# Overflow rows picked from a TensorE ramp, adjacency row sums on TensorE, cutoff polynomial in pairs

**Trace summary.** The page is one execution under the profiler, slowest core; times in us unless marked ns, Lnnn a source line. Parts: engine busy times, 40 slices in busy tenths (PEclk is TensorE's granted clock), DMA queues, the critical chain, the costliest instruction groups (busy, mean ns, idle before and its releaser), DMA issues.

```text
span 444.8 us, 11290 instructions
## 1 busy us (share of the span) xinstructions
PE 384.3 (86%) x3022; PEld 340.6 (77%) x3054; DVE 393.5 (88%) x1773; ACT 320.5 (72%) x811; POOL 278.8 (63%) x710
## 2 busy tenths in 40 slices
PE   3589999899999999999999999999899998998832
PEld 2368888888888888888888888888788888887821
DVE  5858899999999999999999999999999999997632
ACT  2455777778778877778778787777788777887442
POOL 0375746766776666667766766767666667677500
PEclk9869999999999999999999999999999999999965
DMA  5110012221112122111112212111112212100000
GB/s 172 48 48 14 2 49 60 60 62 45 31 47 62 60 61 60 60 62 31 31 60 62 60 60 61 61 51 28 44 60 61 60 62 72 38 25 24 14 13 26
DMA packets 23537, 22.33 MB, mean 50 GB/s; under 512 B 2608, under 2 KB 23344, under 8 KB 23472
## 3 DMA queue, kind: packets, MB, share of 16 engines
q1 hardware_dynamic: 23472, 21.58, 16.3%
HBM read 17.38 MB, written 4.19 MB: 49 GB/s over the span
## 4 chain that ended last, share of the span: by engine, by line
POOLq 32%; issue 30%; POOL 29%; PE 4%; DVE 1%; ACT 1%; DMA 1%; DVEq 0%; SPq 0%; ACTq 0%
POOL OH L332 22%; POOLq L376 9%; POOLq L374 8%; POOLq L388 5%; POOLq L371 5%; POOLq L378 2%; POOL XB L355 2%; POOLq L380 2%; POOL RC L381 2%; POOL live L370 2%; PE AG L921 1%; PE H L921 1%; POOL usq L369 1%; PE Wb L921 1%; PE M L921 1%
## 5 line engine op out<-in xcount | busy, mean ns | idle before, releaser
L921 PE MATMUL AG<-OH,P 128*128 128x128 f32 x768 | 109.3, 279 | 5.7 <-POOL OH L332 5.7
L921 PEld LDWEIGHTS Wb<-packed,S 128*128 128x128 f32 x768 | 102.0, 193 | 3.4
L921 PE MATMUL Wb<-packed,S 128*128 128x128 f32 x768 | 101.9, 276 | 1.8 <-issue 0.2
L332 POOL TENSOR_SCALAR OH<-KEY,SV,RC 128x128 f32<-128x128 f32 x128 | 103.3, 816 | 0.0
L921 PEld LDWEIGHTS AG<-OH,P 128*128 128x128 f32 x768 | 95.7, 192 | 7.0 <-issue 6.9
L332 DVE TENSOR_SCALAR OH<-KEY,SV,RC 128x128 f32<-128x128 f32 x192 | 71.1, 372 | 3.5 <-DVE st L565 0.5
L671 DVE TENSOR_TENSOR P<-Wb,YT 128x512 f32<-128x512 f32 x96 | 65.4, 681 | 5.6 <-PE Wb L921 5.5
L365 POOL TENSOR_TENSOR Z<-V,X 128x256 f32<-128x256 f32 x32 | 23.2, 725 | 67.3 <-DVE V L592 67.3
L377 POOL TENSOR_SCALAR acc<-acc 128x12 f32<-128x12 f32 x160 | 34.3, 214 | 25.7 <-issue 25.7
L375 POOL TENSOR_TENSOR acc<-acc,usq 128x12 f32<-128x12 f32 x160 | 35.0, 219 | 24.2 <-issue 1.1
L516 ACT ACTIVATE S<-E 128x1536 f32<-128x1536 f32 x32 | 47.5, 1485 | 0.0
(11 more groups left out here) (128 smaller groups left out, 912.2 us busy)
## 6 DMA issues: line engine op xcount, KB each, us to landing
ADJ<-in_adjT SPq DMA_DIRECT2D x32, 128.0 KB, 2.1
XT<-in_xT SPq DMA_DIRECT2D x32, 128.0 KB, 2.6
X<-in_x SPq DMA_DIRECT2D x32, 128.0 KB, 2.2
ADN<-in_adj SPq DMA_DIRECT2D x32, 128.0 KB, 2.3
result<-OUT SPq DMA_DIRECT2D x32, 128.0 KB, 2.1
packed<-in_weights SPq DMA_DIRECT2D x1, 256.0 KB, 2.9
rows<-in_biases SPq DMA_DIRECT2D x1, 192.0 KB, 3.5
packed<-in_weights SPq DMA_DIRECT2D x1, 140.0 KB, 2.2
```

What stands on the lines that cost most here:

```text
L332: return eng.tensor_scalar(OH[:, q, :], keys, value, w, ALU.is_equal, ALU.mult)
L921: return nc.tensor.matmul(o, w, m, start=start, stop=stop)
```

**Timings so far.**

| | before |
|---|---|
| time, median of three | 446.4 us (445.71 to 446.64) |
| profiled execution, its own time | 446.64 us |
| its span | 444.8 us |
| PE busy | 384.3 us (86%) |
| VectorE (DVE) busy | 393.5 us (88%) |
| ScalarE (ACT) busy | 320.5 us (72%) |
| GpSimd (POOL) busy | 278.8 us (63%) |
| DMA moved | 22.33 MB, mean 50 GB/s |
| granted PE clock, mean | 0.966 of full |

**Computes.**

```python
# layer 0, d_ij = adj
f_ij = exp(coeff * (d_ij[..., None] - offsets) ** 2)             # 20 radial functions
rcut = 0.5 * (cos(d_ij * pi / 5.0) + 1.0) * (d_ij < 5.0)
y    = x @ w_in2f
W    = (ssp(f_ij @ fw1 + fb1) @ fw2 + fb2) * rcut[..., None]
agg  = einsum('bjf,bijf->bif', y, W)
x    = layernorm(x + ssp(agg @ ow1 + ob1) @ ow2 + ob2)
# layer 1
n_neighbors = adj.sum(axis=-1, keepdims=True)
agg  = einsum('bnm,bmf->bnf', adj / n_neighbors, x)
out  = agg @ W1.T + b1
x    = layernorm(x + where(out >= 0, out, 0.01 * out))
```

**Patch.** Three things. (1) A ramp and the negative ranks are summed by TensorE in PSUM (`REACH`), and the end of each range (`END`) by one more matmul; `SEL` is then one VectorE instruction per graph, in place of `SELa` and `SEL`. (2) The row sums of the adjacency are matmuls with a column of ones from the transposed adjacency that is there already; the load of `adj` and the ScalarE row sums go. VectorE waits for them (with `out_mm`) at a new place, ahead of the residual. (3) The cutoff polynomial takes pairs of terms, with u^4. A few VectorE waits and copies change places.

```diff
-                    nc.gpsimd.tensor_scalar(acc[:], usq[:], COS[6], COS[5], ALU.mult, ALU.add)
-                    for k in range(4, -1, -1):
+                    nc.gpsimd.tensor_tensor(usq2[:], usq[:], usq[:], ALU.mult)
+                    for k in range(3):
+                        nc.gpsimd.tensor_scalar(lines[:, k, :], usq[:], COS[2 * k + 1], COS[2 * k], ALU.mult, ALU.add)
+                    nc.gpsimd.drain()
+                    nc.gpsimd.tensor_scalar(acc[:], usq2[:], COS[6], None, ALU.mult)
+                    nc.gpsimd.drain()
+                    for k in (2, 1, 0):
+                        nc.gpsimd.tensor_tensor(acc[:], acc[:], lines[:, k, :], ALU.add)
                         nc.gpsimd.drain()
-                        nc.gpsimd.tensor_tensor(acc[:], acc[:], usq[:], ALU.mult)
-                        nc.gpsimd.drain()
-                        nc.gpsimd.tensor_scalar(acc[:], acc[:], 1.0, COS[k], ALU.mult, ALU.add)
-                    nc.gpsimd.drain()
+                        if k:
+                            nc.gpsimd.tensor_tensor(acc[:], acc[:], usq2[:], ALU.mult)
+                            nc.gpsimd.drain()
...
-                if on(t, "C2"):
-                    c, rr = turn(cyc, r, 4)
-                    act.wait_ge(loadD[rr], c * 16 + 16)
-                    act_rowsum(act, s, t - 4, rr)
...
+        def v_degree(v, n):
+            v.wait_ge(s["out_mm"], n + 1)
+            wait(v, s["u_ready"], n)
+            nc.vector.reciprocal(rn[:], NS).then_inc(s["rn_ready"], 1)
...
+                if n2:
+                    v_degree(v, t - 5)
                 if n1:
                     wait(v, s["x1_ready"], t - 4)
                     v_residual(v, s, t - 4, slot(r, 4))
                 if n2:
-                    v_rn(v, s, t - 5)
                     v_scale(v, s, t - 5)
...
                 if b2:
-                    if a:
-                        v.wait_ge(s["top8_ready"], t + 1)
-                    if n1 or n2:
-                        v.wait_ge(s["st_ready"], t - 3)
                     hot(t - 2, rb, 1)
-                elif a or n1 or n2:
-                    nc.vector.drain()
                 if a:
+                    v.wait_ge(s["top8_ready"], t + 1)
                     for g in range(G):
                         last = nc.vector.match_replace(KEY2[:, g, :], top[:, g, 1:9], key[:, g, :], -1.0)
                     last.then_inc(s["key2_ready"], 1)
...
+                if n1 or n2:
+                    v.wait_ge(s["st_ready"], t - 3)
...
                     v.wait_ge(s["rank_mm"], t + 1)
-                    nc.vector.tensor_copy(tab[:, :, NV], RANK).then_inc(s["rank_ready"], 1)
-                    v.wait_ge(s["rank_ready"], t + 1)
-                    nc.vector.tensor_tensor(end[:], tab[:, :, NV], cnt[:, ra, :], ALU.add)
+                    wait(v, s["keys_mm"], t)
                     for g in range(G):
-                        last = nc.vector.tensor_scalar(SELa[:, g, :], iota[:], tab[:, g, NV:NV + 1], None, ALU.is_ge)
-                    last.then_inc(s["sela_ready"], 1)
+                        last = nc.vector.scalar_tensor_tensor(SEL[:, g, :], REACH[:, g, :], END[:, g:g + 1], iota[:], ALU.min, ALU.is_gt)
+                    last.then_inc(s["sel_ready"], 1)
+                    nc.vector.tensor_scalar(news[:, 3:5], END, float(N), None, ALU.subtract).then_inc(s["news_ready"], 1)
+                    nc.vector.tensor_scalar(tab[:, :, NV], REACH[:, :, 0], -1.0 / STEEP, 0.5, ALU.mult, ALU.add).then_inc(s["rank_ready"], 1)
                 if b2:
                     hot(t - 2, rb, 5)
-                if a:
-                    v.wait_ge(s["sela_ready"], t + 1)
-                    wait(v, s["keys_mm"], t)
-                    for g in range(G):
-                        last = nc.vector.scalar_tensor_tensor(SEL[:, g, :], iota[:], end[:, g:g + 1], SELa[:, g, :],
-                                                              ALU.is_lt, ALU.mult)
-                    last.then_inc(s["sel_ready"], 1)
-                    nc.vector.tensor_scalar(news[:, 3:5], end[:], float(N), None, ALU.subtract).then_inc(s["news_ready"], 1)
...
+        def pe_degree(ra):
+            for g in range(G):
+                mm(NS[:, g:g + 1], ADJ[:, ra, g * N:(g + 1) * N], ones[:, 0:1])
...
             def rank(t, r):
                 pe.wait_ge(s["cnt_ready"], t + 1)
                 pe.wait_ge(s["y_ready"], t + 1)
-                mm(RANK, upper[:], cnt[:, slot(r), :]).then_inc(s["rank_mm"], 1)
+                n = cnt[:, slot(r), :]
+                mm(REACH, ones_h[:], ramp[:].unsqueeze(1).broadcast_to([N, G, N]), stop=False)
+                mm(REACH, upper_k[:], n.unsqueeze(2).broadcast_to([N, G, N]), start=False)
+                mm(END, upper_i[:], n).then_inc(s["rank_mm"], 1)
...
                 if on(t, "C2"):
+                    pe_degree(turn(cyc, r, 4, UNROLL)[1])
                     pe_agg2(pe, s, t - 4, r4, turn(cyc, r, 4, UNROLL)[1])
```

More of the change, by code:

```diff
@@ L50 @@
 KEYS = 4
+STEEP = 256.0
 UNROLL = 2 * RING
@@ L84, in build @@
         upper = sb("upper", [N, N], BF16)
+        upper_k = sb("upper_k", [N, N], BF16)
+        upper_i = sb("upper_i", [N, N], BF16)
+        ramp_f = sb("ramp_f", [N, N])
+        ramp = sb("ramp", [N, N], BF16)
         ones = sb("ones", [N, N])
@@ L116, in build @@
         cnt = sb("cnt", [N, RING, G], BF16)
-        end = sb("end", [N, G])
         SEL = sb("SEL", [N, G, N])
-        SELa = sb("SELa", [N, G, N])
         rel = sb("rel", [N, G])
@@ L126, in build @@
         usq = sb("usq", [N, SLOTS])
+        usq2 = sb("usq2", [N, SLOTS])
+        lines = sb("lines", [N, 3, SLOTS])
         acc = sb("acc", [N, SLOTS])
@@ L157, in build @@
         X1 = sb("X1", [N, RING, G * C])
-        ADN = sb("ADN", [N, RING, G * N])
+        ADN = sb("ADN", [N, 1, G * N])
         scrap = sb("scrap", [N, G * N])
@@ L185, in build @@
         T1, T2, T3, T4 = (H[:, k, 0:G * N].rearrange("p (g c) -> p g c", g=G) for k in range(4))
-        RANK = M[:, 504:506]
+        REACH = M[:, 0:G * N].rearrange("p (g c) -> p g c", g=G)
+        END = M[:, 504:506]
+        NS = H[:, 3, G * N:G * N + G]
         KR = H[:, 2, G * N:2 * G * N]
@@ L207, in build @@
         loadX = [sem(f"loadX{r}") for r in range(RING)]
-        loadD = [sem(f"loadD{r}") for r in range(RING)]
         stored = [sem(f"stored{r}") for r in range(RING)]
-        names = ("key_ready top8_ready key2_ready top16_ready over_ready first_ready tab_ready cnt_ready news_ready rank_mm rank_ready sela_ready sel_ready "
+        names = ("key_ready top8_ready key2_ready top16_ready over_ready first_ready tab_ready cnt_ready news_ready rank_mm rank_ready sel_ready "
                  "y_mm y_ready gather_mm keys_mm ka_ready yo_ready rel_ready mask_ready picked_ready slots_ready vb_ready "
@@ L213, in build @@
                  "agg_mm agg_ready ow1_mm e2_ready s2_ready ow2_mm xb_ready z_ready "
-                 "x1_ready a2_mm ns_ready out_mm rn_ready u_ready v_ready z2_ready out_ready "
+                 "x1_ready a2_mm out_mm rn_ready u_ready v_ready z2_ready out_ready "
                  "flags_ready st_ready mv_ready rs_ready shift_ready").split()
@@ L280, in load_x @@
             sp.dma_start(X[:, r, :], x[n]).then_inc(loadX[r], 16)
-        def load_d(sp, n, r):
-            wait(sp, s["ns_ready"], n - 2)
-            sp.dma_start(ADN[:, r, :], adj[n]).then_inc(loadD[r], 16)
         @block.sync
@@ L302, in step @@
                     load_x(sp, t - LAG["B2"], slot(r, LAG["B2"]))
-                if has(LAG["C2"]):
-                    load_d(sp, t - LAG["C2"], slot(r, LAG["C2"]))
                 lag = LAG["N2"] + AHEAD
@@ L610, in _ @@
             nc.vector.tensor_scalar(part5[:], part[:], float(MAIN), None, ALU.add)
+            nc.vector.tensor_scalar(ramp_f[:], iota[:], STEEP, STEEP / 2, ALU.mult, ALU.add)
             nc.vector.drain().then_inc(v_c0, 1)
+            nc.vector.tensor_scalar(upper_k[:], upper[:], -STEEP, None, ALU.mult)
+            nc.vector.tensor_tensor(upper_i[:], upper[:], ident[:], ALU.add)
+            nc.vector.tensor_scalar(ramp[:], ramp_f[:], ident[:, 0:1], None, ALU.mult).then_inc(v_c0, 1)
             def columns():
@@ L812, in step @@
                     nc.vector.tensor_copy(SV[:, ra, :].rearrange("p (m c) -> p m c", c=PER)[:, 0:GROUPS:2, :], tab[:, :, 0:PER])
-                    nc.vector.tensor_copy(SV[:, ra, 4:8:2], tab[:, :, 4])
-                if a:
                     v.wait_ge(s["rel_ready"], t + 1)
@@ L817, in step @@
                                             rel[:].unsqueeze(2).broadcast_to([N, G, NV - MAIN]), ALU.is_equal).then_inc(s["mask_ready"], 1)
+                    nc.vector.tensor_copy(SV[:, ra, 4:8:2], tab[:, :, 4])
                 if a or c1:
@@ L954, in _ @@
         def _(pe):
-            pe.wait_ge(v_c0, 1)
+            pe.wait_ge(v_c0, 2)
             pe.wait_ge(w_dma, 16)
```

**Forecast.** The prediction took the TensorE-VectorE loop, 12.61 us per pair of graphs, as the bound. Added and removed terms summed to about 0.7 us in each of 28 steps, 19 us, giving 465 us, between 450 and 478; chance of slower 0.78.

**Effect.** New time over old: 1.0256, so slower.

| | before | after |
|---|---|---|
| time, median of four | 446.2 us (445.71 to 446.64) | 457.72 us (457.24 to 457.79) |
| ratio | 1 | 1.0256, 95% interval 1.0238 to 1.0274 |
| span of the profiled execution | 444.8 us | 455.9 us |

A forecast was written before the change was run, and what follows sets the result against it.

The forecast's parts named there:

- two engines pass a chain to and fro and the loop sets the period, not VectorE's sum: TensorE waits 0.71 us for `cnt`, VectorE about 0.2 us a step for TensorE's products; their loop sets the 12.61 us period.
- the row sums, the polynomial and the selection only give slack to engines off the loop: ScalarE's row sums, GpSimd's Horner stages and VectorE's `SELa` and `end` lie beside the loop; removing them only gives slack.
- The sum: Per step, 0.28 + 0.3 + 0.4 - 0.2 - 0.1 = about 0.7 us longer, in 28 steps, 19 us.
- ramp matmuls before the first scatter: On TensorE after `cnt`, two 256-column bf16 matmuls cost about 0.22 us, with weight loads 0.28.
- degree matmuls: On TensorE before `agg2`, four more weight loads cost 0.25 to 0.45 us a step; 0.3 entered the sum.
- residual behind the reciprocal and `out`: On VectorE, the reciprocal now comes first and waits for `out`, so the residual moves about 0.4 us later.
- gather's wait for the selection: On TensorE, the gather's short wait for `SEL` goes away, a gain of about 0.2 us a step.
- VectorE's fewer waits around the statistics: On VectorE, fewer waits around the statistics return about 0.1 us a step.
- The count of 28 steps: The loss of about 0.7 us falls in each of the 28 steps with both the rank and the second layer.
- The way to the other side: Degree hides in gaps, `out` ends early, VectorE's shorter work sets the period: about 0.3 us a step gained, some 437 us.

**Why the prediction held, and where its sizes were off.**

**The main cause.** The kernel became 11.5 us slower because the change put 0.45 us of degree matmuls (the adjacency row sums) on the TensorE half of a closed loop, and moved VectorE's residual behind a wait for the end of that half. In the loop VectorE's edge count (`cnt`) releases the rank matmul, TensorE then runs through gather, `ow1`, `agg2` and `out` without a gap, and VectorE's next step starts from these products. Without the degree matmuls the changed kernel took 444.89 us instead of 457.72; with the residual alone put back ahead of the wait, 450.83 us. With the same degree matmuls moved ahead of the rank, where TensorE waited 1.16 us a step for the edge count, and the reciprocal behind the selection, it took 434.63 us: below the 446.2 us of the kernel before. In that run 0.45 us of the 0.82 us a step that came back lie where the degree had stood, and 0.38 us between `out` and the instruction that scales it (`U`). So the work is not too much for TensorE; its place was wrong.

**That two engines pass a chain to and fro and the loop sets the period, not VectorE's sum: right.** VectorE was the busiest engine before (88% of the span); its busy time fell from 393.5 to 363.0 us, and the kernel became slower. Moving work to other places, with VectorE's busy time unchanged at 363.0 us, then took 23.1 us off. The Trainium skill, "Perfetto Trace Analysis", section "Identifying the Most-Contended Engine", would start with the engine of the highest occupancy. This case's times disagree: the waits of the two engines for each other told more than occupancy.

**That the row sums, the polynomial and the selection only give slack to engines off the loop: right for the polynomial, incomplete for the selection, not tested alone for the row sums.** With the Horner steps put back, 0.73 us more of GpSimd's chain a step, the kernel took 459.07 us, and its step stayed at 13.02 us. This also warns of the page's chain of work that ended last. Before and after it is nearly all GpSimd and its queue; the line of the page after reads:

```profile
issue 34%; POOL 32%; POOLq 25%; PE 4%; DVE 1%; ACT 1%; DMA 1%; SPq 0%; DVEq 0%; ACTq 0%
```

GpSimd waits 2.87 us a step for VectorE in that same trace, so its chain is not what sets the step.

The prediction gave the selection 0.2 us a step, for the gather's wait. Between the two traces the way from the first scatter (the one-hot matmuls `AG<-OH,P` behind the rank) to `ow1` fell by 0.29 us, from 3.31 to 3.02. That gain is not VectorE's shorter work. In a few steps of the kernel before, the large GpSimd operation `YW` started only behind the selection, and there the same way (242.33 to 245.35) took 3.02 us already, in a step of 12.31 us:

```profile
242.33 1.13 PE L921 MATMUL AG<-OH,P 128*128 128x128 f32 x8
...
243.43 0.61 DVE L794 SCALAR_TENSOR_TENSOR SEL<-iota,end,SELa 128x128 f32<-128x128 f32 x2
...
245.35 0.61 PE L921 MATMUL H<-AGG,packed 128*128 128x128 f32 x4
```

In most of the others `YW` ran beside one of the two `SEL` instructions, which then took about 0.81 us instead of 0.34. The prediction left this meeting of the two engines out. With the old selection put back into the changed kernel, the way was longer by 0.84 us than with the new one, and the kernel took 476.52 us. There `YW` starts 0.35 us earlier against the rank matmul than in the kernel before: GpSimd's way to it is shorter by 0.55 us with the paired polynomial, and VectorE's way to the rank by only 0.21. It then falls on the selection's first half, which takes 1.00 us instead of 0.51, and the next large GpSimd operation falls on the second. The new selection, which reads the ramp from PSUM, ran beside the same GpSimd operation in 0.62 us for two, and with the Horner steps put back, where `YW` starts behind it, in 0.62 us as well. That the meeting is the cause is read from the same instructions with and without it, not from a run that moves it alone. The Trainium skill, "SBUF — State Buffer", section "Who interferes with whom", states that a VectorE instruction with two SBUF inputs, or a `tensor_scalar` in a two-port mode, contends with GpSimd, and that one with at most one SBUF input outside these modes does not; these rows agree with it, though none shows the mode of the `tensor_scalar`.

**The sum: 0.7 us a step was predicted, 0.41 measured.** What was off is the sizing of the terms, not the loop:

| term, us a step | predicted | between the traces |
|---|---|---|
| ramp matmuls before the first scatter | +0.28 | +0.16 |
| degree matmuls | +0.30 (0.25 to 0.45) | +0.45 |
| residual behind the reciprocal and `out` | +0.40 | +0.30 |
| gather's wait for the selection | -0.2 | -0.29 |
| VectorE's fewer waits around the statistics | -0.1 | -0.21 |
| sum | +0.7 | +0.41 |

The terms that lengthen the loop were near in sum (0.98 against 0.91), in part by luck: the ramp and the residual were taken 0.12 and 0.10 us too large, the degree 0.15 too small. The terms that shorten it were taken too small (0.3 against 0.50). The two ramp matmuls hold TensorE 0.12 and 0.11 us, near the 0.22 predicted without weight loads, and the two-column matmul behind them holds the scatter 0.03 us where it held it 0.10 before. The degree matmuls cost their upper bound: four passes of one column moved take the 0.45 us that four passes of 128 columns take elsewhere in the trace. Of VectorE's 0.21 us, 0.18 lie between the start of the statistics (`BATCH_NORM_STATS2`) and that of the one-hot behind it, 0.96 us before and 0.78 after, where the change took two waits away; no run put them back. The count of 28 steps was right: 28 x 0.41 = 11.5 us. The predicted 465 us missed 457.7 by 7 us, inside the range of 450 to 478.

**The way to the other side** was that the degree hides in gaps and VectorE's shorter work sets the period, some 437 us (0.3 us over 28 steps would be 438). It did not happen as the change was written: TensorE has no gap between `ow1` and `agg2`. With the degree moved into TensorE's wait and the reciprocal behind the selection, the kernel came to 434.63 us. The number is near, the mechanism is another: TensorE still waited 0.17 us a step for VectorE and VectorE 0.43 us for TensorE, so the loop still set the period.

**What to carry to other kernels.**

Where two engines each wait for the other once a round, cut that loop into pieces and price a change piece by piece: here 0.73 us of GpSimd's work beside the loop was worth nothing in a step, 0.45 us of matmuls put on it cost 0.45 us a round, and the same matmuls set into the idle time just before the hand-over cost the loop nothing. Before moving an instruction ahead in an in-order engine, ask whether its wait is later than that of what it now holds up. An engine with slack still has timing that matters: a shift of 0.35 us went with its large operations landing on another engine's short critical ones.

**What the runs showed of the hardware.**

Four passes of f32 matmuls with one moving column, each with its own weight load of 128 columns, lengthened TensorE's way by 0.45 us (0.89 to 1.34 us, and 0.89 again without them), as long as four passes with 128 moving columns take from start to start (225.18 to 225.63 us). Two `tensor_scalar` of 128x128 f32 took 0.51 us with no large GpSimd operation beside them and 1.00 us beside a GpSimd `tensor_tensor` of 128x256; two `scalar_tensor_tensor` that read one large operand from PSUM took 0.62 us beside the same operation and 0.62 us without it. One `scalar_tensor_tensor` with both large operands in SBUF took 0.34 us without and about 0.81 us beside it.
